# Written-out last attention steps with three sends each, and the first expert tile issued ahead of the last one on TensorE

## The chip, the core and the metric

One core of one Trainium2 chip runs the whole kernel. The metric is the device time of one execution in microseconds (us). One profiled execution shows the work of each engine: TensorE (PE), VectorE (DVE), ScalarE (ACT), GpSimd (POOL) and SyncE (SP), and the DMA queues.

## The reference

The input `x` has 32 batches of 256 tokens of 128 values. It is normalised, and two branches are added to it: causal attention with 16 heads of 8 (its result normalised with gamma and beta), and a mixture of 8 experts, of which each token uses the best two.

```
xn  = layernorm(x)
q, k, v = split(xn @ w_qkv)                       # 16 heads of 8
att = softmax(causal(q @ k.T / sqrt(8))) @ v
a   = layernorm(att @ w_proj + b_proj + xn) * gamma + beta
p   = softmax(xn @ Wr.T)                          # 8 experts, the top 2 kept
f   = sum over kept e of p[e] * (gelu(xn @ W1[e] + b1[e]) @ W2[e] + b2[e])
out = x + a + f
```

## The kernel before

**Order of the stages.** The kernel normalises all tokens and computes the router's logits, then runs attention batch by batch, then the experts over "slots" (token copies sorted by expert), then adds everything up. All engines have their own instruction stream, written by hand; they meet at semaphores.

**Attention** is a pipeline of 36 steps (0 to 35). Batch b is in stage PROJECT in step b (q and k, line 1096), MAXIMA in step b+1 (row maxima from scores, `m0` to `m11`, lines 1068 and 1072, reduced by VectorE at line 873), SOFT in step b+2 (scores `s0` to `s5`, lines 1054 and 1058; exponentials on ScalarE, line 630; the causal mask on GpSimd, line 537; then the first half of the value products `o0`, line 1089), FINISH in step b+3 (second half `o1`, also line 1089; transposes `oT0`, `oT1`, normalisation on VectorE, lines 880 and 882; output projection `proj`, line 1134; `x2` and its statistics, lines 898 to 907; the power instruction on GpSimd, line 567) and LAST in step b+4 (`last`, lines 913 and 920). The list `USES` fixes the order inside a step for every engine; a matmul result waits for its bank to be emptied. `o0` needs the masks of `s0` to `s2`, `o1` of the next step those of all six. Steps 0 to 3 are written out, a loop of two steps per turn runs steps 4 to 29, and steps 30 to 35 are written out again.

**Routing.** VectorE picks the experts (`picks`) after step 0 and computes each token's slot (`places`) after step 1, as a chain of 57 instructions that each wait for the one before; the last 16 (lines 848 to 862) pack the expert of every slot tile into integers. TensorE (scores of step 2) and GpSimd wait for all 57.

**Sends.** From step 2 on GpSimd scatters the 64 token tiles to their slots in DRAM (`x_slots`), two per step, after `m0` and after `s2`. A send (`send_tile`, lines 515 to 529) copies the record and the two slot columns, waits for ScalarE's copy of the tokens, and issues two indirect DMAs (line 528).

**Weights.** The 8 pieces of W1 and W2 are loaded in steps 31 to 34, two per step, and each is split into a high half (ScalarE, line 677) and a low half (VectorE, line 940). They lie over `xnT_all`, which the projections of the last batches still read. After its last step VectorE makes the bias halves (lines 945 to 948).

**Experts.** 72 tiles of 256 slots: SyncE loads a tile (line 450) once all sends have landed; TensorE transposes it (line 1179); ScalarE copies the high half (line 702), VectorE the low half (line 973); twelve products of the first layer (line 1202); gelu (line 687), halves (lines 693, 958, 960); second layer (lines 1186 and 1193) two tiles later; ScalarE weights the result (line 714) and GpSimd scatters it (line 578). TensorE starts with the first tile when every bank of the attention is empty, all pieces are split and the bias halves are there (lines 1164 to 1167).

Of the kernel before, what the change touches and what calls it, by code (L numbers as in the profile page):

```python
# [10 lines left out]
ALU = mybir.AluOpType  # L11
# [3 lines left out]
P = 128  # L15


def attention_and_moe(nc, x, w_qkv, w_proj, b_proj, gamma, beta, w_router, w1, b1, w2, b2, out):
# [23 lines left out]
    with ctx:  # L42
# [67 lines left out]
        past = probs[:, 4, 0:NS * E].rearrange("p (t e) -> p t e", e=E)  # L110
# [28 lines left out]
        fill = sb("fill", [P, NS * S // P // 16, SW])  # L139
        send = sb("send", [P, 2, 2, SW])  # L140
# [69 lines left out]
        route_counts = sem("route_counts")  # L210
        send_rows_ready = sem("send_rows_ready")
# [41 lines left out]

        SCORES = [(0, (0,)), (0, (1,)), (1, (0, 1)), (0, (2,)), (0, (3,)), (1, (2, 3))]
# [43 lines left out]
        def steps(eng, step, after=((), ())):  # L298

            first_whole = STAGES - 1  # L300
            count = (B - 1 - first_whole) // 2 * 2
            for s in range(first_whole):
                step(s, s % 2)
                for other in after[s] if s < len(after) else ():
                    other()
            with eng.Fori(0, count // 2) as i:
                for k in range(2):
                    step(i * 2 + (first_whole + k), k)
            for s in range(first_whole + count, B + STAGES - 1):
                step(s, s % 2)  # L310

# [7 lines left out]
        def tiles(eng, step, load=True):  # L319

            experts = experts_of(eng, 0) if load else None
            for s in range(UNROLL):
                step(s, s, experts)
            with eng.Fori(0, NS // UNROLL - 1) as i:
                experts = experts_of(eng, i + 1) if load else None
                for k in range(UNROLL):
                    step(i * UNROLL + (UNROLL + k), k, experts)
            experts = experts_of(eng, NS // UNROLL) if load else None
            step(NS, 0, experts)
            step(NS + 1, 1, experts)  # L330
# [7 lines left out]
        def pieces(s):  # L338


            first_piece = 2 * (s - (B - 1)) if isinstance(s, int) else PIECES
            return range(first_piece, first_piece + 2) if 0 <= first_piece < PIECES else ()
# [10 lines left out]
        ROUTE_DONE = 57  # L353
# [13 lines left out]
        def _(sp):  # L367
# [72 lines left out]
            for u in range(2):  # L440
                sp.wait_ge(sent[u], 32 * (NT // 2))

# [21 lines left out]
        def _(pool):  # L464
# [50 lines left out]
            def send_tile(t, u):  # L515


# [5 lines left out]
                pool.tensor_copy(send_i[:, u, :], slot_i[:, bass.ds(t, 1), :].rearrange("p a d -> p (a d)")).then_inc(send_ready, 1)  # L523
                pool.wait_ge(send_rows_ready, t + 1)
                pool.wait_ge(send_ready, t * 2 + 2)
                pool.nop(nofuse=True)
                for c in range(2):
                    pool.indirect_dma_start(out=x_slots, out_offset=bass.IndirectOffsetOnAxis(ap=send_i[:, u, c:c + 1], axis=0),  # L528
                                            in_=send[:, u, c, :], in_offset=None).then_inc(sent[u], 16)
# [21 lines left out]
            def step(s, par):  # L551
# [3 lines left out]
                for _, what, stage_ in USES:  # L555
                    if what[0] == "s" and what != "shift" and has(s, SOFT):
                        mask(s, int(what[1:]))
                    if what in SEND_AFTER and has(s, SEND):
                        u = SEND_AFTER.index(what)
                        send_tile(s * 2 + (u - 2 * SEND), u)  # L560
                    if what == SUM_AFTER and has(s, FINISH):
                        sums(s)
# [22 lines left out]
        def _(act):  # L585
# [60 lines left out]
            def step(s, par):  # L646
                for _, what, stage_ in USES:
# [24 lines left out]
                    if what in SEND_AFTER and has(s, SEND):  # L672
                        u = SEND_AFTER.index(what)
                        copy_send(s * 2 + (u - 2 * SEND), u)
# [3 lines left out]

            steps(act, step, after=((exp_of_logits,),))

            act.wait_ge(expert_weights, 32)
# [13 lines left out]
            def tile(s, k, experts):  # L695
# [4 lines left out]
                if first(s):  # L700
                    act.wait_ge(xg_T_filled, s + 1)
                    act.activation(xgT[:, par, 0, :], bank[("misc", "maxA")[par]][:, 0:S], ACT.Copy).then_inc(xg_T_high, 1)
# [14 lines left out]
            tiles(act, tile)  # L717
# [8 lines left out]
        def _(dve):  # L726
# [99 lines left out]
            def places():  # L826
# [21 lines left out]
                then(V.tensor_tensor(past[:, :, :], tile_start[:, :].rearrange("p (t o) -> p t o", o=1).to_broadcast([P, NS, E]),  # L848
                                     over_tiles(ends[:, :], NS), ALU.is_ge))
                then(V.tensor_reduce(expert[:, :], past[:, :, :], axis=AX.X, op=ALU.add))  # L850
                then(V.tensor_scalar(padded_experts[:, 2:2 + NS], expert[:, :], float(E - 1), None, ALU.min))
                for j in range(FIELDS):
                    u, place = divmod(j, FIELDS // 2)
                    field = padded_experts[:, j:j + UNROLL * (RUNS - 1) + 1:UNROLL]
                    if place == 0:
                        then(V.tensor_copy(packed[:, u, :], field))
                    else:
                        then(V.scalar_tensor_tensor(out=packed[:, u, :], in0=field, scalar=float(1 << BITS * place), in1=packed[:, u, :],
                                                    op0=ALU.mult, op1=ALU.add))
                then(V.tensor_copy(packed_i[:, :, :], packed[:, :, :]))  # L860
                then(V.tensor_scalar(packed_i[:, 1, :], packed_i[:, 1, :], BITS * FIELDS // 2, None, ALU.logical_shift_left))
                then(V.tensor_tensor(packed_i[:, 0, :], packed_i[:, 0, :], packed_i[:, 1, :], ALU.bitwise_or))
                assert route_count == ROUTE_DONE, route_count

# [58 lines left out]
            def step(s, par):  # L923
                for _, what, stage_ in USES:
# [8 lines left out]
                    elif what == "proj":  # L933
                        add_and_measure(s)
                    if what == LAST_AFTER and has(s, LAST):
                        last(s)
                for i in pieces(s):

                    dve.wait_ge(piece_high, i + 1)
                    V.tensor_tensor(part_of(i, 1), piece[i % 2], part_of(i, 0), ALU.subtract).then_inc(piece_low, 1)  # L940

            steps(dve, step, after=((picks,), (places,)))

            dve.wait_ge(expert_weights, 32)
            V.memset(b2_parts[:, :, :], 0.0).then_inc(b2_ready, 1)
            V.tensor_copy(b2_high[0:2, :, :], b2_twice[:, :, :]).then_inc(b2_ready, 1)
            dve.wait_ge(b2_ready, 2)
            V.scalar_tensor_tensor(out=b2_parts[0:2, :, :], in0=b2_high[0:2, :, :], scalar=minus_row[:, :], in1=b2_twice[:, :, :],
                                   op0=ALU.mult, op1=ALU.add).then_inc(b2_ready, 1)
# [13 lines left out]
            def tile(s, k, experts):  # L963
                quad = k % 4
                par = quad % 2
                if first(s):
# [6 lines left out]
                    V.tensor_tensor(xgT[:, par, 1, :], bank[("misc", "maxA")[par]][:, 0:S], xgT[:, par, 0, :], ALU.subtract).then_inc(xg_T_ready, 1)  # L973
# [5 lines left out]
            tiles(dve, tile, load=False)  # L979
# [11 lines left out]
        def _(pe):  # L991
# [170 lines left out]
            steps(pe, step, after=((), (count_picks,)))  # L1162

            for name in filled:
                pe.wait_ge(emptied[name], B * sum(n == name for n, _, _ in USES))
            pe.wait_ge(piece_low, PIECES)
            pe.wait_ge(b2_ready, 3)
            PRODUCTS = ((0, 0), (0, 1), (1, 0))

            def tile(s, k, experts):  # L1170
# [3 lines left out]
                if first(s):  # L1174
# [3 lines left out]
                    for t in range(2):  # L1178
                        last = nc.tensor.transpose(bank[("misc", "maxA")[par]][:, P * t:P * (t + 1)], xg[:, quad, t, 0:D], ident[:, :])  # L1179
# [27 lines left out]
            tiles(pe, tile)  # L1207
# [25 lines left out]
```

## Time and profile before

| | us |
|---|---|
| three runs | 862.18 to 866.63, median 864.94 |
| the profiled execution | 864.86 |
| its span | 863.1 |
| TensorE busy | 702.6 (81%) |
| VectorE busy | 667.5 (77%) |
| ScalarE busy | 553.1 (64%) |
| GpSimd busy | 551.7 (64%) |

The rows further down show the groups' lines as the views give them. A timeline row has the start in us from the span's start, the busy time, engine, line of the code, operation, what it writes and reads, how many instructions are merged, and in brackets how long its engine sat idle before it and what ended that. A row by stretch has the stretch, its length, the busy time (and count of instructions) of PE, PEld (weight loads), DVE, ACT and POOL, the granted clock, the DMA share and GB/s. `PEclk` is the granted clock of TensorE as a share of 2.4 GHz; 0.5 is its lower level, 1.2 GHz.

### The profile page before, as it was taken

To read this page: it belongs to the slowest core of one execution; us is meant where nothing else is said; L and a number is where in the kernel's file an instruction comes from. 1 tells how busy PE (TensorE), PEld (TensorE's weight loads), DVE (VectorE), ACT (ScalarE), POOL (GpSimd) and SP (SyncE) were. 2 spreads that over 40 slices of the span, in tenths; PEclk is the share of its full clock that TensorE was granted. 3 is DMA by queue.
4 is the path that set the end of the run, shared out by engine and by line. 5 is a ranking of instruction groups with operands and counts; after the bars stand their busy time and mean duration, and the time that the engine had idled before them with its cause. 6 is when DMAs were issued, how large, how long until landed. Compare 5 with 4: busy or idle time off the path is not lost. (4 is left out here: it accounts for less than half of the span.)

```text
span 863.1 us, 26078 instructions
## 1 busy us (share of the span) xinstructions
PE 702.6 (81%) x7698; PEld 524.5 (61%) x7700; DVE 667.5 (77%) x1570; ACT 553.1 (64%) x1125; POOL 551.7 (64%) x724
## 2 busy tenths in 40 slices
PE   0553399999999999999999998648999999999900
PEld 0332266666666666666666665327888898888800
DVE  5857877888888888888898888655777777777745
ACT  0571075767676767676766666627989999999800
POOL 6410067777877878787878777742767776667710
PEclk9986799999999999999999999957999999999955
DMA  8913032323232232323232324221332333323189
GB/s 264 395 4 122 25 106 74 112 75 109 86 101 89 95 105 82 104 80 104 80 105 80 107 78 128 65 79 48 85 84 80 86 86 83 83 80 83 56 258 337
DMA packets 107092, 92.85 MB, mean 108 GB/s; under 512 B 16554, under 2 KB 89394, under 8 KB 107060
## 3 DMA queue, kind: packets, MB, share of 16 engines
q1 hardware_dynamic: 89300, 69.82, 26.2%
q0 software_dynamic: 8704, 17.97, 6.5%
q10 hardware_dynamic: 9056, 4.66, 1.8%
q8 instruction: 17, 0.28, 0.1%
q14 instruction: 15, 0.12, 0.0%
HBM read 43.63 MB, written 48.51 MB: 107 GB/s over the span
## 5 line engine op out<-in xcount | busy, mean ns | idle before, releaser
L578 POOL DMA_INDIRECT parts_dram<-o_T,dest x144 | 161.1, 1118 | 84.5 <-issue 48.4
L630 ACT ACTIVATE probs<-wide 128x1024 f32<-128x1024 f32 x192 | 188.7, 1018 | 32.6 <-PE wide L1058 16.8
L528 POOL DMA_INDIRECT x_slots<-send,send_i x128 | 128.3, 1003 | 71.7 <-POOL send_i L523 40.9
L537 POOL TENSOR_SCALAR_AFFINE_SELECT probs<-probs 128x512 f32<-128x512 f32 (+1 forms) x192 | 146.6, 788 | 26.3 <-ACT probs L630 25.8
L873 DVE TENSOR_REDUCE shift<-bank_maxA 128x2 f32<-128x512 f32 (+1 forms) x192 | 132.0, 687 | 11.3 <-PE bank_maxA L1072 7.7
L873 DVE TENSOR_REDUCE shift<-bank_maxB 128x2 f32<-128x512 f32 (+1 forms) x192 | 131.5, 685 | 4.2
L687 ACT ACTIVATE probs<-wide,b_all 128x256 f32<-128x256 f32 x288 | 121.4, 478 | 15.7 <-PE wide L1202 9.4
L1089 PE MATMUL bank_head<-probs,v_aug 128*32 128x256 f32 (+1 forms) x2048 | 98.4, 333 | 23.6 <-POOL probs L537 23.6
L1202 PE MATMUL wide<-lgT,xnT_all 128*128 128x256 f16 x864 | 109.3, 277 | 3.0 <-DVE lgT L973 3.0
L960 DVE TENSOR_TENSOR probs<-probs 128x512 f16<-128x512 f32 x144 | 99.8, 693 | 4.9 <-ACT probs L693 1.1
L1068 PE MATMUL bank_maxA<-k_cat,q_diag 128*128 128x128 f16 (+1 forms) x512 | 75.4, 250 | 29.8 <-DVE shift L873 18.5
L1089 PEld LDWEIGHTS bank_head<-probs,v_aug 128*32 128x32 f32 x2048 | 59.2, 111 | 64.7 <-issue 22.0
L1202 PEld LDWEIGHTS wide<-lgT,xnT_all 128*128 x864 | 78.9, 99 | 15.5 <-issue 4.1
L662 ACT ACTIVATE o_T<-bank_head 128x512 f32<-128x512 f32 x64 | 38.2, 597 | 67.9 <-PE bank_head L1089 67.9
L1054 PE MATMUL wide<-q_diag,k_cat 128*128 128x512 f16 x256 | 75.8, 379 | 0.0
L1068 PE MATMUL bank_maxB<-k_cat,q_diag 128*128 128x256 f16 (+1 forms) x512 | 74.7, 249 | 0.5 <-DVE shift L873 0.2
L1068 PEld LDWEIGHTS bank_maxA<-k_cat,q_diag 128*128 128x128 f16 x512 | 38.2, 98 | 52.4 <-DVE shift L873 26.8
L1068 PEld LDWEIGHTS bank_maxB<-k_cat,q_diag 128*128 128x128 f16 x512 | 42.0, 98 | 31.0 <-DVE shift L873 12.1
L1072 PE MATMUL bank_maxA<-mask,ident 128*128 128x256 f16 (+1 forms) x192 | 59.8, 312 | 0.0
L1072 PE MATMUL bank_maxB<-mask,ident 128*128 128x256 f16 (+1 forms) x192 | 59.8, 311 | 0.0
L1193 PE MATMUL bank_head<-xnT_all,probs 128*128 x864 | 55.5, 220 | 0.0
L1193 PE MATMUL bank_maxB<-xnT_all,probs 128*128 x864 | 55.1, 219 | 0.2 <-DVE probs L960 0.2
(172 smaller groups left out, 1315.7 us busy)
## 6 DMA issues: line engine op xcount, KB each, us to landing
qk_rows<-split SPq DMA_DIRECT2D x32, 512.0 KB, 3.2
x_slots<-fill SPq DMA_DIRECT2D x16, 585.0 KB, 8.1
fill<-x_slots SPq DMA_DIRECT2D x72, 130.0 KB
q_diag<-qk_rows SPq DMA_DIRECT2D x256, 32.0 KB
k_cat<-qk_rows SPq DMA_DIRECT2D x64, 128.0 KB
xn_all<-parts_dram SPq DMA_DIRECT2D x8, 1024.0 KB, 11.8
out<-x_all ACTq DMA_DIRECT2D x8, 512.0 KB, 9.6
parts_dram<-o_T,dest POOLq DMA_INDIRECT x144
```

What stands on the lines that cost most here:

```text
L528: pool.indirect_dma_start(out=x_slots, out_offset=bass.IndirectOffsetOnAxis(ap=send_i[:, u, c:c + 1], axis=0), in_=send[:, u, c, :], in_of ...
L537: pool.affine_select(out=part, in_=part, compare_op=ALU.is_ge, fill=0.0, base=0, pattern=[[0, n], [1, P]], channel_multiplier=-1).then_inc ...
L578: pool.indirect_dma_start(out=parts_dram, out_offset=bass.IndirectOffsetOnAxis(ap=dest[:, of, t:t + 1].bitcast(U32), axis=0), in_=y[:, of ...
L630: act.activation(probs[:, u, :], ps[:, :], ACT.Exp, scale=SCALE).then_inc(empty, 1)
L687: act.activation(hT[:, par, c, :], wide[par][:, S * c:S * (c + 1)], ACT.Gelu, bias=b1_all[:, bass.ds(e, 1), c:c + 1].rearrange("p a b -> p ...
L873: V.tensor_reduce(dst, ps[:, :].rearrange("p (j k) -> p j k", j=nh), axis=AX.X, op=ALU.max, negate=True).then_inc(empty, 1)
L960: V.tensor_tensor(hT_parts[:, par, 1, cs, :], hT[:, par, cs, :], hT_parts[:, par, 0, cs, :], ALU.subtract).then_inc(h_parts_ready, 1)
L1068: M(ps[:, keys * n_:keys * (n_ + 1)], q_diag[:, 1 - par, g, j, P * qt:P * (qt + 1)], k_cat[:, 1 - par, g, 0:keys], start=(n_ == 0), stop=F ...
L1072: M(dst, ident16[:, :], mask16[:, :].rearrange("p (o k) -> p o k", o=1).to_broadcast([P, nh, P]), start=False, stop=True, skip_group_check ...
L1089: last = M(dst, v_aug[:, of, kt, J * g + j, :], p_, start=(kt == 0), stop=(kt == 1), skip_group_check=True)
L1193: last = M(results[:, D * t:D * (t + 1)], hT_parts[:, par, hp, c, P * t:P * (t + 1)], w2_parts[:, wp_, bass.ds(e_2, 1), c, :].rearrange("p ...
L1202: last = M(wide[par][:, S * c:S * (c + 1)], w1_parts[:, wp_, bass.ds(e_1, 1), P * c:P * (c + 1)].rearrange("p a d -> p (a d)"), xgT[:, par ...
```

## The change

- The loop ends at step 23; steps 24 to 35 are written out (`TAIL = 24`).
- From step 24 on three token tiles are sent per step, after `m0`, `s1` and `s3`, so that the last one goes out in step 30; the written-out sends take their slots directly and don't copy them.
- The weight pieces are taken one per step, in steps 24 to 30, and the last in step 32; a low half is made one step later than the high half, ahead of the output projection's sum.
- The 16 instructions that pack the experts leave the chain of routing (57 becomes 41) and run on VectorE at the end of step 32, behind the bias halves, which move there too. Their scratch tile moves into `fill`, so the first tile's load now waits for them.
- Ahead of step 34 each engine does its part of the first slot tile: transposes, halves and first layer. The banks of the transposes change places (`maxA` for even tiles, `misc` for odd ones).

```diff
+        past = fill[:, :, :].rearrange("p r d -> p (r d)")[:, 0:NS * E].rearrange("p (t e) -> p t e", e=E)
...
+        TAIL = 24
+        TAIL_TILE = 2 * (TAIL - SEND)
+        TAIL_SENDS = ("m0", "s1", "s3")
...
-            count = (B - 1 - first_whole) // 2 * 2
+            count = TAIL - first_whole
...
+                if s == B + 2 and first_tile:
+                    experts = first_tile()
...
-            first_piece = 2 * (s - (B - 1)) if isinstance(s, int) else PIECES
...
+            if not isinstance(s, int):
...
+            return [i for i in range(PIECES) if s == TAIL + i + (i == PIECES - 1)]
...
+        def sends(s, what):
...
+            if not isinstance(s, int) or s < TAIL:
+                return [s * 2 + (u - 2 * SEND) for u in range(2) if SEND_AFTER[u] == what and has(s, SEND)]
+            return [t for u in range(3) for t in (TAIL_TILE + 3 * (s - TAIL) + u,) if TAIL_SENDS[u] == what and t < NT]
...
-        ROUTE_DONE = 57
+        EXPERTS_PACKED = 16
+        ROUTE_DONE = 41
...
+            sp.wait_ge(packing, EXPERTS_PACKED)
...
-                pool.tensor_copy(send_i[:, u, :], slot_i[:, bass.ds(t, 1), :].rearrange("p a d -> p (a d)")).then_inc(send_ready, 1)
+                if not still:
+                    pool.tensor_copy(send_i[:, u, :], slot_i[:, bass.ds(t, 1), :].rearrange("p a d -> p (a d)")).then_inc(send_ready, 1)
...
-                pool.wait_ge(send_ready, t * 2 + 2)
+                pool.wait_ge(send_ready, TAIL_TILE + t + 1 if still else t * 2 + 2)
...
+                    index = slot_i[:, t, c:c + 1] if still else send_i[:, u, c:c + 1]
...
+                    for t in sends(s, what):
+                        send_tile(t, t % 2 if isinstance(t, int) else SEND_AFTER.index(what))
...
-            steps(act, step, after=((exp_of_logits,),))
...
-            act.wait_ge(expert_weights, 32)
...
-            tiles(act, tile)
+            def first_tile():
+                act.wait_ge(expert_weights, 32)
+                act.wait_ge(packing, EXPERTS_PACKED)
+                experts = experts_of(act, 0)
+                tile(0, 0, experts)
...
+            experts = steps(act, step, after=((exp_of_logits,),), first_tile=first_tile)
+            tiles(act, tile, experts=experts, begun=1)
...
-                then(V.tensor_tensor(past[:, :, :], tile_start[:, :].rearrange("p (t o) -> p t o", o=1).to_broadcast([P, NS, E]),
...
+            def pack_experts():
...
+                dve.wait_ge(slots_filled, 256)
+                then_pack(V.tensor_tensor(past[:, :, :], tile_start[:, :].rearrange("p (t o) -> p t o", o=1).to_broadcast([P, NS, E]),
...
-                then(V.tensor_reduce(expert[:, :], past[:, :, :], axis=AX.X, op=ALU.add))
...
+                then_pack(V.tensor_reduce(expert[:, :], past[:, :, :], axis=AX.X, op=ALU.add))
...
-                assert route_count == ROUTE_DONE, route_count
...
+                assert packing_count == EXPERTS_PACKED, packing_count
...
+                        for i in pieces(s - 1) if isinstance(s, int) else ():
+                            low_piece(i)
...
-                for i in pieces(s):
...
-                    dve.wait_ge(piece_high, i + 1)
-                    V.tensor_tensor(part_of(i, 1), piece[i % 2], part_of(i, 0), ALU.subtract).then_inc(piece_low, 1)
...
-            steps(dve, step, after=((picks,), (places,)))
...
-            dve.wait_ge(expert_weights, 32)
-            V.memset(b2_parts[:, :, :], 0.0).then_inc(b2_ready, 1)
...
+                if isinstance(s, int) and s == B:
+                    split_b2()
+                    pack_experts()
...
+            def split_b2():
+                dve.wait_ge(rows_stored, 16 * B)
+                dve.wait_ge(expert_weights, 32)
+                V.memset(b2_parts[:, :, :], 0.0).then_inc(b2_ready, 1)
...
-            tiles(dve, tile, load=False)
+            steps(dve, step, after=((picks,), (places,)), first_tile=lambda: tile(0, 0, None))
+            tiles(dve, tile, load=False, begun=1)
...
-            steps(pe, step, after=((), (count_picks,)))
...
-            for name in filled:
-                pe.wait_ge(emptied[name], B * sum(n == name for n, _, _ in USES))
-            pe.wait_ge(piece_low, PIECES)
-            pe.wait_ge(b2_ready, 3)
...
-                        last = nc.tensor.transpose(bank[("misc", "maxA")[par]][:, P * t:P * (t + 1)], xg[:, quad, t, 0:D], ident[:, :])
+                        last = nc.tensor.transpose(bank[("maxA", "misc")[par]][:, P * t:P * (t + 1)], xg[:, quad, t, 0:D], ident[:, :])
...
-            tiles(pe, tile)
+            def first_tile():
+                all_emptied(("maxA", "wide0"))
+                pe.wait_ge(piece_low, PIECES)
+                pe.wait_ge(b2_ready, 3)
+                pe.wait_ge(packing, EXPERTS_PACKED)
+                experts = experts_of(pe, 0)
+                tile(0, 0, experts)
...
+            experts = steps(pe, step, after=((), (count_picks,)), first_tile=first_tile)
+            all_emptied(filled)
+            tiles(pe, tile, experts=experts, begun=1)
```

## Rows read from the trace of the kernel before

**Rows 1.** Busy time by stretch: length, PE, PEld, DVE, ACT, POOL, PEclk, DMA, GB/s
```profile
417.54:502.65 85.11, 82.20 (x864) 55.97 (x865) 74.09 (x169) 57.26 (x91) 67.16 (x103) 1.00 0.29 93
502.65:532.20 29.55, 26.55 (x284) 18.37 (x285) 25.07 (x57) 19.91 (x31) 22.32 (x35) 1.00 0.28 91
532.20:550.10 17.90, 12.33 (x133) 8.12 (x134) 13.95 (x29) 10.53 (x16) 12.65 (x18) 1.00 0.30 90
550.10:565.61 15.51, 9.61 (x91) 5.06 (x91) 7.70 (x17) 9.40 (x14) 12.80 (x18) 0.89 0.29 87
565.61:592.76 27.15, 13.24 (x78) 8.69 (x79) 14.22 (x35) 8.26 (x15) 5.01 (x4) 0.51 0.25 68
```

**Rows 2.** Waits, 140 to 500 us; columns: us in total, times, longest us
```profile
POOL x_slots L528 <- issue: 15.5, 51, 0.3
PE bank_head L1089 <- POOL probs L537: 11.1, 25, 0.5
```

**Rows 3.** Timeline of GpSimd over one steady step
```profile
422.40 0.64 POOL L537 TENSOR_SCALAR_AFFINE_SELECT probs<-probs 128x512 f32<-128x512 f32 x1 [0.67 <-ACT probs L630]
426.01 0.18 POOL L521 COPY send<-record 128x4 int32 x1
426.13 0.17 POOL L523 COPY send_i<-slot_i 128x2 uint32 x1
429.37 2.27 POOL L537 TENSOR_SCALAR_AFFINE_SELECT probs<-probs 128x512 f32<-128x512 f32 x3
436.55 0.64 POOL L537 TENSOR_SCALAR_AFFINE_SELECT probs<-probs 128x512 f32<-128x512 f32 x1 [0.67 <-ACT probs L630]
```

**Rows 4.** Timeline of GpSimd in step 30, behind the loop
```profile
507.61 0.97 POOL L528 DMA_INDIRECT x_slots<-send,send_i  x1 [2.14 <-ACT probs L630]
```

**Rows 5.** Timeline of VectorE and TensorE early in the kernel
```profile
100.71 0.76 DVE L848 TENSOR_TENSOR probs<-tile_start,ends 128x576 f32<-128x576 f32 x1
105.19 0.69 DVE L873 TENSOR_REDUCE shift<-bank_maxA 128x4 f32<-128x512 f32 x1
105.94 0.61 PE L1068 MATMUL bank_maxA<-k_cat,q_diag 128*128 128x256 f16 x2 [12.53 <-DVE shift L873]
```

**Rows 6.** Timeline of TensorE and VectorE in a steady step
```profile
417.54 1.51 PE L1089 MATMUL bank_head<-probs,v_aug 128*32 128x256 f32 x32 [0.46 <-POOL probs L537]
429.71 0.42 DVE L898 TENSOR_TENSOR x<-bank_head,xpb 128x256 f32<-128x256 f32 x1 [1.22 <-PE bank_head L1134]
```

**Rows 7.** Timeline of VectorE and GpSimd: a low half, and the power instruction with and without it
```profile
431.75 0.73 POOL L567 TENSOR_TENSOR rstd<-mv,half 128x2 f32<-128x2 f32 x1
532.00 1.21 DVE L940 TENSOR_TENSOR xnT_all<-stage,xnT_all 128x1024 f16<-128x1024 f32 x1
532.17 1.63 POOL L567 TENSOR_TENSOR rstd<-mv,half 128x2 f32<-128x2 f32 x1
```

**Rows 8.** Timeline of TensorE in step 32
```profile
540.62 0.40 PE L1068 MATMUL bank_maxA<-k_cat,q_diag 128*128 128x128 f16 x4 [1.99 <-DMA k_cat<-qk_rows]
```

**Rows 9.** Timeline of VectorE and TensorE, step 33 to the first tile
```profile
553.07 0.26 DVE L880 RECIPROCAL rden<-bank_misc 128x16 f32<-128x16 f32 x1 [0.83 <-PE bank_misc L1111]
559.57 2.79 PE L1089 MATMUL bank_head<-probs,v_aug 128*32 128x256 f32 x32 [3.23 <-POOL probs L537]
574.58 0.42 DVE L898 TENSOR_TENSOR x<-bank_head,xpb 128x256 f32<-128x256 f32 x1 [1.49 <-PE bank_head L1134]
579.45 0.48 DVE L945 MEMSET split<- 128x512 uint32 x1
580.50 1.27 DVE L948 SCALAR_TENSOR_TENSOR split<-split,minus_row,b_twice 2x1024 f16<-2x1024 f16 x1
582.78 0.68 PE L1179 MATMUL bank_misc<-ident,fill 128*128 128x128 f32 x2 [8.23 <-DVE split L948]
584.68 2.74 PE L1202 MATMUL wide<-lgT,xnT_all 128*128 128x256 f16 x12 [1.22 <-DVE lgT L973]
```

## What the change does to the time: a prediction

> **What bounds the kernel now.** I cut the span at the moments when TensorE starts `o1`, the second half of a batch's value products (line 1089, the first one in a step that waits for GpSimd). "o1(24)" is that moment in step 24. The busy times by stretch [rows 1] show five stages around the change: steps 24 to 29 take 85.11 us, 14.18 each, at the full clock (2.4 GHz, granted 1.00); steps 30 and 31 together 29.55; step 32 takes 17.90, step 33 takes 15.51, and from o1(34) to the first product of the second layer 27.15 pass, there at a mean grant of 0.51, almost all at 1.2 GHz. The first question is what sets 14.18. The busy shares say TensorE (82.20 of 85.11), but the table of waits of the steady part has one wait of TensorE alone: for GpSimd's mask, 25 times, 0.5 us each [rows 2]. So I read GpSimd's timeline [rows 3]. Its first mask of a step waits 0.67 us for ScalarE's exponentials; from there (422.40) it runs without a pause to the end of the sixth mask (429.37 + 2.27 = 431.64), with one send of a token tile in between (426.01 to 429.37, 3.36 us). TensorE then starts o1, makes the next scores, ScalarE their exponentials, and GpSimd begins again at 436.55. 9.24 + 4.91 = 14.15 us: the step is a closed ring, GpSimd's window of masks and then a leg over TensorE and ScalarE. The other send, before the first mask, lies beside that leg and has 0.67 us to spare. The trace confirms that lateness in this ring is paid in full: at the exit of the loop, in step 30, a descriptor instruction started 2.14 us after the one before it instead of 0.30 [rows 2, 4]. Less the spare 0.67 the 1.84 are 1.17 us, and steps 30 and 31 together are 29.55 - 28.36 = 1.19 us over two steady ones.
>
> **The change, part by part.**
>
> *Route.* The 16 instructions that pack the experts leave the early chain of VectorE. They ran from 100.71 to 105.19 while TensorE stood still for 12.53 us behind them [rows 5]: **-4.48 us**, all on the path; what is late next is VectorE itself, which goes straight on with the maxima.
>
> *Three sends a step in steps 24 to 29.* Steps 24 to 29 send three tiles instead of two, step 30 sends two, steps 31 to 33 none (20 tiles either way). The first send stays beside the leg. The second and third both lie between masks (behind `s1` and `s3`), inside the ring. A send costs 3.36; the written-out ones leave out the copy of the slots, 426.13 - 426.01 = 0.12, so 3.24. The window grows from 9.24 to 9.24 - 3.36 + 2 x 3.24 = 12.36, the ring to 12.36 + 4.91 = 17.27. That is 3.12 more per step, six steps: **+18.7 us**. Nothing else is as long: TensorE's work is 82.20 / 6 = 13.7 us a step, and the send beside the leg still fits its 4.91. ScalarE's third copy for a send and its half of a weight piece lie in its idle time (85.11 - 57.26 over six steps, 4.6 us each) [rows 1]. SyncE issues one piece per step instead of two, ahead of the key loads, in a time in which TensorE waits for masks anyway.
>
> *Loop exit.* It moves from step 30 to step 24 and still meets the ring: **+1.2** there (0 to 1.2), and 1.2 less in step 30.
>
> *Low halves of the weight pieces.* One per step, 1.21 us, on VectorE ahead of the output projection, where it idles 1.22 us in a steady step [rows 6]. VectorE is thus covered; GpSimd is not. Where such an instruction ran at 532.00, GpSimd's small power instruction took 1.63 us in place of 0.73 [rows 7]. In steps 25 to 30 the low half falls beside masks of the ring. One instruction of GpSimd lost 0.90; a mask may lose the whole 1.21, or nothing if it starts first. I take 0.6 in each of six steps, **+3.6** (0 to 7.3). The Trainium skill's page "SBUF — State Buffer", section "SBUF: two separate sides", says that a VectorE instruction with two SBUF inputs and a GpSimd instruction that reads SBUF exclude each other, whichever starts first, for the whole instruction. By that the term would be up to 7.3 and the total 878.4; the row bears out that one waits for the other, but not that all of it is lost each time.
>
> *Steps 30 and 31.* Step 30 has one send in the ring, as before, step 31 none. Without GpSimd the bound is VectorE: 14.15 less its 1.22 idle [rows 6] is 12.93, + 1.21 for the piece = 14.14. Together 28.3 against 29.55: **-1.3**, nearly all of it the loop exit.
>
> *Step 32.* Before, pieces on VectorE and SyncE made it 17.90; TensorE waited 1.99 for keys behind two pieces [rows 8]. After, with no send and no low half, TensorE's path without its 0.5 us wait for the mask [rows 2] is left, 14.15 - 0.5 = 13.65. One piece is still loaded ahead of the keys, 0 to 2.0; I take 0.65. 14.3 against 17.90: **-3.6** (-4.3 to -2.3).
>
> *Step 33 to the second layer.* At the end of step 32 VectorE now makes the bias halves, 2.32 us (579.45 to 581.77) [rows 9], and the 16 packing instructions, 4.48 [rows 5]: 6.8 us. The cover is thin: behind them wait the normalisations of step 33, and behind these TensorE's second transposes, the scores `s3` and all that follows. The first normalisation was at 553.07, 2.97 after o1(33); now at about 7.4, so 4.4 later. Against that, `o0` no longer waits 3.23 for a mask behind a send [rows 9]. Net 4.4 - 3.2 = +1.2. The new wait for the packing holds the tile loads on SyncE's queue and, on TensorE and ScalarE, all of step 34; it ends long before `proj` of step 33 and costs nothing itself. Then the first tile stands ahead of o1(34), in series: the register load of the experts, about 1.0 (581.77 to 582.78), and transposes, ScalarE's and VectorE's halves and twelve products, 582.78 to 584.68 + 2.74 = 4.64 [rows 9]. The clock had fallen to 1.2 GHz after that 3.23 us pause: 32 products took 2.79, against 1.51 in the steady step [rows 6, 9]. Now VectorE causes a pause of about 4 us earlier in the step, so I take these at 1.2 GHz too. o1(34) comes 15.5 + 1.2 + 5.6 = 22.3 after o1(33). What was behind it shrinks: before, two low halves, `last`, the bias halves and two first layers stood ahead of the second layer, 27.15. After, x2 ends 9.4 after o1(34) (574.58 + 0.42 - 565.61), then tile 1's transposes to its products (4.64), 1.3 for VectorE's measure and `last` ahead of its half, and tile 2's transposes 0.6: 16.0. Sum 22.3 + 16.0 = 38.3 against 15.51 + 27.15 = 42.66: **-4.3**. Bounds: at 2.4 GHz throughout, the stage is 7 us shorter, -11.3; with the packing slowed by its neighbours, -2.
>
> **Sum** against the profiled execution's own 864.86 us (span 863.1 and 1.76 around it; the median of three, 864.94, is the same): -4.48 + 18.7 + 1.2 + 3.6 - 1.3 - 3.6 - 4.3 = +9.8, **874.7 us**.
>
> **The rivals.** *The third send is hidden, and the kernel is faster.* The place is the ring in steps 24 to 29. If the scatter instructions could be issued while masks run, the terms 18.7 and 3.6 fall away: 864.86 - 4.48 + 1.2 - 1.3 - 3.6 - 4.3 = 852.4. With the low halves as above it decides once the extra send costs under 0.8 us a step, (4.3 + 0.5) / 6 (up to 2.2 the change stays within 0.5%). For it: GpSimd is busy only 67.16 of 85.11 [rows 1]. Against it: the loop exit was paid at full price, and the pauses of 0.3 us between the two scatters of a send [rows 2] come with every send. Chance 0.10. *The transition pays it back.* The clock holds in steps 33 and 34 (-7) and the low halves cost GpSimd nothing (-3.6): 864.1, no change. Against it is the pause of 4 us in step 33. Chance 0.17. *The low half blocks a mask for its whole length*, 1.21 in each of six steps: 7.3 in place of 3.6, 878.4. Chance 0.10. This is what the rule of "SBUF — State Buffer" above would make of it. *The clock falls inside steps 24 to 29*, as TensorE now waits some 2.6 us before `o0` and 0.8 before o1. At 1.2 GHz `o0` takes 2.79 - 1.51 = 1.28 longer [rows 6, 9], and the last scores and the last mask come that much later: +1.2 a step, 882. Against it: step 32 was busy 12.33 of 17.90 and kept a grant of 1.00 [rows 1]. Chance 0.08.
>
> **How the numbers follow.** My forecast has 0.55, 874.7, in itself 869.5 to 879. The two costlier rivals lie on the same side. The range 866 to 883 takes these in with part of the transition rival, and leaves out the hidden send and the lower half of the transition rival, near 0.2. Faster by over 0.5% 0.10, within 0.5% 0.17, slower by over 0.5% 0.73; 0.5% is about what a measurement of this kernel can tell from no change.
>
> **What would show it.** In the profile after: o1(24) some 4.5 us earlier; six steps of about 17 us with TensorE waiting on the mask at `o0`, where now it waits only at `o1`; masks near 1.6 us beside a low half; step 32 near 14; TensorE standing before the second transposes of step 33 until VectorE has packed; tile 1's transposes right behind x2 of step 34. I am wrong if steps 24 to 29 stay under 15.5 us each, or if TensorE runs on at 2.4 GHz from step 33 into the tiles.

## The result, and the profile after

The changed kernel takes 879.77 us (median; 877.09 to 882.71) against 865.39 (862.11 to 867.92): ratio 1.0178, 95% interval 1.0156 to 1.0200. It is **slower**, by 1.6 to 2.0%. The profiled execution takes 878.5 us with a span of 876.8, 13.7 more than the span of before.

Busy time by stretch in the changed kernel (length, PE, PEld, DVE, ACT, POOL, granted clock, DMA share, GB/s), cut at the same moments as [rows 1] and at the first product of the second layer:

```profile
414.11:523.04 108.93, 86.87 (x864) 60.44 (x865) 90.78 (x174) 64.87 (x103) 82.59 (x109) 0.95 0.32 101
523.04:553.42 30.38, 26.68 (x285) 18.32 (x285) 27.96 (x59) 18.76 (x28) 17.92 (x24) 1.00 0.31 97
553.42:567.78 14.36, 12.17 (x133) 8.20 (x133) 11.68 (x28) 8.97 (x12) 6.89 (x10) 1.00 0.20 57
567.78:591.01 23.23, 15.60 (x104) 8.03 (x104) 13.85 (x37) 7.83 (x10) 9.58 (x12) 0.66 0.13 30
591.01:605.22 14.21, 8.33 (x65) 5.38 (x65) 6.77 (x25) 5.58 (x11) 0.73 (x1) 0.74 0.05 11
605.22:876.80 271.58, 220.20 (x2850) 201.05 (x2848) 188.32 (x438) 206.47 (x567) 160.40 (x144) 0.92 0.39 114
```

| stretch | before | after | change | forecast |
|---|---|---|---|---|
| start to o1(24) | 417.54 | 414.11 | -3.43 | -4.48 |
| steps 24 to 29 | 85.11 | 108.93 | +23.82 | +22.9 (18.7 + 1.2 + five low halves of 0.6) |
| steps 30 and 31 | 29.55 | 30.38 | +0.83 | -0.7 (-1.3 + one low half) |
| step 32 | 17.90 | 14.36 | -3.54 | -3.6 |
| step 33 | 15.51 | 23.23 | +7.72 | +6.8 |
| o1(34) to the second layer | 27.15 | 14.21 | -12.94 | -11.15 |
| second layer to the end | 270.34 | 271.58 | +1.24 | 0 |

*Steps 24 to 29.* Waits of TensorE there (us in total, times, longest), and then GpSimd's timeline over one of these steps:

```profile
PE bank_head L1134 <- POOL probs L559: 20.1, 11, 2.7
```
```profile
454.38 0.64 POOL L559 TENSOR_SCALAR_AFFINE_SELECT probs<-probs 128x512 f32<-128x512 f32 x1 [0.79 <-ACT probs L651]
457.90 1.00 POOL L550 DMA_INDIRECT x_slots<-send,slot_i  x1 [0.77 <-issue]
459.20 0.97 POOL L550 DMA_INDIRECT x_slots<-send,slot_i  x1 [0.31 <-ACT send L662]
460.18 1.75 POOL L559 TENSOR_SCALAR_AFFINE_SELECT probs<-probs 128x1024 f32<-128x1024 f32 x2
462.89 1.45 POOL L550 DMA_INDIRECT x_slots<-send,slot_i  x1 [0.77 <-issue]
464.64 0.97 POOL L550 DMA_INDIRECT x_slots<-send,slot_i  x1 [0.30 <-issue]
465.63 1.68 POOL L559 TENSOR_SCALAR_AFFINE_SELECT probs<-probs 128x512 f32<-128x512 f32 x2
...
490.44 0.96 POOL L550 DMA_INDIRECT x_slots<-send,slot_i  x1 [2.03 <-ACT probs L651]
```

The first mask still waits for ScalarE by 0.79, and from there to 465.63 + 1.68 = 467.31 GpSimd doesn't pause but for the steps of two sends: a window of 12.93, where 12.36 was forecast. TensorE pays it at `o0` (up to 2.74 each) and at o1. The last row is an extra loss in step 28 (19.18 us, against 17.93 in steps 25 and 26): the second scatter of a send starts 2.03 us after the first in place of 0.30, as in step 30 of the kernel before [rows 4]. No wait in the program stands between the two; the engine named merely ended last. It doesn't belong to the loop's exit: that is at step 24 here, where the second scatter follows after 0.30. In every profile of this case it is the 114th scatter of GpSimd, the second one of the 57th tile sent.

*VectorE* in a ring step, and at step 33, where it packs the experts; then four of these packing instructions in the kernel before; then three of the last four in step 33, with GpSimd's mask beside them:

```profile
462.26 1.21 DVE L983 TENSOR_TENSOR xnT_all<-stage_T,xnT_all 128x1024 f16<-128x1024 f32 x1
...
569.96 0.74 DVE L886 TENSOR_TENSOR fill<-tile_start,ends 128x576 f32<-128x576 f32 x1
571.97 2.14 DVE L896 SCALAR_TENSOR_TENSOR packed<-padded_experts,packed 128x10 f32<-128x10 f32 x4
574.73 1.61 DVE L896 SCALAR_TENSOR_TENSOR packed<-padded_experts,packed 128x10 f32<-128x10 f32 x4
577.00 0.26 DVE L918 RECIPROCAL rden<-bank_misc 128x16 f32<-128x16 f32 x1
```
```profile
102.73 0.79 DVE L858 SCALAR_TENSOR_TENSOR packed<-padded_experts,packed 128x10 f32<-128x10 f32 x4
```
```profile
574.63 1.08 POOL L559 TENSOR_SCALAR_AFFINE_SELECT probs<-probs 128x1024 f32<-128x1024 f32 x1
574.73 1.00 DVE L896 SCALAR_TENSOR_TENSOR packed<-padded_experts,packed 128x10 f32<-128x10 f32 x1
575.77 0.38 DVE L896 SCALAR_TENSOR_TENSOR packed<-padded_experts,packed 128x10 f32<-128x10 f32 x2
```

The low half at 462.26 meets no mask but a scatter: that took 1.45 us, its neighbours 1.00. The packing lasts from 569.96 to 577.00, 7.04 us where it took 4.48 in [rows 5]. The longer time is a wait for GpSimd: the instruction at 574.73 ends at 575.73, GpSimd's mask at 575.71, and the next two, with GpSimd idle, take 0.38 together. Behind the packing stands the first normalisation, 9.22 after o1(33). TensorE at `o0` of step 30, in step 33, at the second layer, and (last two rows) early in the kernel:

```profile
534.93 1.51 PE L1134 MATMUL bank_head<-probs,v_aug 128*32 128x256 f32 x32 [1.85 <-POOL probs L559]
...
577.64 1.12 PE L1156 MATMUL bank_misc<-ident,o_T 128*128 128x128 f32 x4 [4.89 <-DVE o_n L920]
581.76 2.79 PE L1134 MATMUL bank_head<-probs,v_aug 128*32 128x256 f32 x32
605.22 1.90 PE L1235 MATMUL bank_head<-xnT_all,probs 128*128 x24
...
101.42 0.61 PE L1113 MATMUL bank_maxA<-k_cat,q_diag 128*128 128x256 f16 x2 [8.06 <-DVE shift L911]
135.16 0.40 PE L1113 MATMUL bank_maxA<-k_cat,q_diag 128*128 128x128 f16 x4 [1.19 <-DMA k_cat<-qk_rows]
```

In step 33 TensorE stood still for 4.89 us, and `o0` at 581.76 took 2.79, the duration at 1.2 GHz. Early on its pause is 8.06 in place of 12.53 [rows 5], 4.47 less.

### The profile page after: what moved, and what is told of

Its sections match the earlier page's. It is cut to its first block and busy times, and to the rows that moved or that the text cites. A ratio compares the mean times of both kernels' runs of the same rounds, so it can differ in the third digit from the quotient of the medians.

```text
span 876.8 us, 25634 instructions
## 1 busy us (share of the span) xinstructions
PE 709.5 (81%) x7698; PEld 528.5 (60%) x7700; DVE 679.4 (77%) x1570; ACT 554.1 (63%) x1125; POOL 548.8 (63%) x704
## 5 line engine op out<-in xcount | busy, mean ns | idle before, releaser
L1134 PE MATMUL bank_head<-probs,v_aug 128*32 128x256 f32 (+1 forms) x2048 | 100.8, 339 | 35.6 <-POOL probs L559 35.4
L550 POOL DMA_INDIRECT x_slots<-send,send_i x88 | 88.2, 1002 | 48.1 <-POOL send_i L544 31.5
L1134 PEld LDWEIGHTS bank_head<-probs,v_aug 128*32 128x32 f32 x2048 | 61.7, 112 | 77.1 <-issue 39.6
L1099 PE MATMUL wide<-q_diag,k_cat 128*128 128x512 f16 x256 | 77.6, 387 | 0.0
L550 POOL DMA_INDIRECT x_slots<-send,slot_i x40 | 43.2, 1079 | 23.3 <-issue 19.5
```

What stands on the lines that cost most here:

```text
L1134: last = M(dst, v_aug[:, of, kt, J * g + j, :], p_, start=(kt == 0), stop=(kt == 1), skip_group_check=True)
```

## The experiments

Each starts from the changed kernel and edits it as shown. All medians but one stand against 864.56 to 865.02 us of the kernel before, run beside them.

### Two sends per step

```diff
-            if not isinstance(s, int) or s < TAIL:
-                return [s * 2 + (u - 2 * SEND) for u in range(2) if SEND_AFTER[u] == what and has(s, SEND)]
-            return [t for u in range(3) for t in (TAIL_TILE + 3 * (s - TAIL) + u,) if TAIL_SENDS[u] == what and t < NT]
+            return [s * 2 + (u - 2 * SEND) for u in range(2) if SEND_AFTER[u] == what and has(s, SEND)]
```

> The changed kernel with one part undone: two sends a step (after m0 and s2) up to step 33, as before; everything else of the change stays. Ring theory (a second send between masks is paid in full): steps 24 to 29 fall from 108.9 us together to 85 to 88, steps 30 and 31 to about 29, step 33 grows a little by the sends that come back; the kernel takes 857 to 861 us, less than before the change. Rival (the written-out code, the piece loads or the low halves make steps 24 to 29 long): they stay above 16 us each and the time above 872.

863.65 us, ratio 0.9975 (0.9956 to 0.9995): a little above the range, and so is the stage. Steps 24 to 29, a scatter and the low half that met it in step 26, and the late scatter:

```profile
415.83:507.06 91.23, 82.20 (x864) 56.63 (x865) 85.16 (x174) 62.66 (x97) 72.31 (x91) 1.00 0.35 112
```
```profile
456.12 2.22 POOL L548 DMA_INDIRECT x_slots<-send,slot_i  x1 [0.30 <-issue]
...
456.28 1.22 DVE L981 TENSOR_TENSOR xnT_all<-stage_T,xnT_all 128x1024 f16<-128x1024 f32 x1
...
511.88 0.97 POOL L548 DMA_INDIRECT x_slots<-send,slot_i  x1 [2.02 <-ACT probs L649]
```

Without the third send the stage is 108.93 - 91.23 = 17.7 us shorter, more than the whole loss of 14.4. 91.23 is still 6.12 over before: four of the steps are 15.35 instead of 14.18, 1.17 each. There the low half holds a scatter up for its whole length (2.22 - 1.00 = 1.22). Here the loop ends at step 24 too, and the late scatter stands in step 30, again as the 114th.

The Trainium skill's page "SBUF — State Buffer", section "SBUF: two separate sides", tells in its box "The 'DVE blocks DMA' trap (SWDGE)" that GpSimd can't write the descriptors of its DMAs while VectorE runs an operation in a 2-port mode, such as an f32 copy within SBUF. Here VectorE's operation is a subtraction of two tensors, and the rows show a like loss for it, 1.22 us.

### Without the low halves

```diff
-                V.tensor_tensor(part_of(i, 1), piece[i % 2], part_of(i, 0), ALU.subtract)
+                V.tensor_tensor(part_of(i, 1)[:, 0:8], piece[i % 2][:, 0:8], part_of(i, 0)[:, 0:8], ALU.subtract)
...
+                    act.activation(part_of(i, 1), piece[i % 2], ACT.Copy, scale=0.0)
```

> The changed kernel with VectorE's low halves cut to 8 of 1024 columns; ScalarE writes zeros in their place (so the low halves of the expert weights are left out). If a low half holds up GpSimd's scatter by 0.46 to 0.72 us in each of steps 25 to 29: those steps fall from 17.9 to 18.2 to about 17.4, the kernel by 2.5 to 4 us, to 876 to 877. If the low halves cost nothing: within 1 us of 879.8. If they are what makes the steps long: below 870.

876.53 us (1.0148; 1.0104 to 1.0193). The interval overlaps that of the changed kernel, so the times alone don't show a saving. Steps 24 to 29 take 106.70 in its one profile, 2.2 less, or 0.45 on average in each of the five steps with a low half; 0.6 was forecast. Other profiles with the changed kernel's code in these steps took 109.70 and 110.84, so this size is uncertain. The scatters bear it out: where a low half stood they now take 1.00 (at 461.60), in the changed kernel 1.45 to 1.72.

### The packing spread over steps 24 to 31

`pack_experts` only lists the 16 instructions, and `pack_some` issues two of them, ahead of the output projection's sum.

```diff
                     split_b2()
-                    pack_experts()
...
                             low_piece(i)
+                        if isinstance(s, int) and 24 <= s < 32:
+                            if s == 24:
+                                pack_experts()
+                            pack_some()
```

> The changed kernel with the 16 packing instructions spread over steps 24 to 31, two a step on VectorE beside the output projection, where it waits; the bias halves stay at the end of step 32. If the packing makes the pause in step 33: from the o1 of step 33 to that of step 34 it falls from 23.2 us to 17 to 19, and the kernel by 4 to 6, to 874 to 876. If the first tile in series is all of it: step 33 stays above 22 and the time within 1 us of 879.8.

871.83 us (1.0074; 1.0044 to 1.0105), 7.9 less than the changed kernel and more than was expected. Step 33, and o1(34) to the second layer:

```profile
569.18:583.52 14.34, 10.29 (x104) 5.88 (x104) 9.14 (x21) 7.62 (x10) 10.55 (x12) 0.97 0.20 49
583.52:599.09 15.57, 9.75 (x65) 6.14 (x65) 6.78 (x25) 5.57 (x11) 0.73 (x1) 0.61 0.03 9
```

Step 33 falls from 23.23 to 14.34, more than the packing's 7.04: without the pause the grant stays at 0.97 in it, against 0.66.

### The second send outside the ring

```diff
-        TAIL_SENDS = ("m0", "s1", "s3")
+        TAIL_SENDS = ("m0", "m2", "s3")
```

> The changed kernel with its second send moved from behind s1 to behind m2, so that two of the three sends lie ahead of the first mask, outside the masks, and one inside. The number of sends a step is the same. Ring theory: window 9.1 + two sends and the power instruction 7.3 = 16.4 a step, some 0.5 more for the low half, against 17.3 to 18: steps 24 to 29 together 100 to 102, step 30 with no send between masks about 14.2, the kernel 869 to 873. If only the number of sends counts: within 1.5 us of 879.8.

872.72 us (1.0088; 1.0055 to 1.0121); the stage took 105.78 and step 30 15.49, both more than expected. Three of its steps (25 to 27), and GpSimd's rows in one:

```profile
430.69:482.45 51.76, 41.25 (x433) 28.78 (x434) 44.15 (x91) 32.38 (x51) 41.95 (x55) 1.00 0.35 107
```
```profile
447.95 0.73 POOL L588 TENSOR_TENSOR rstd<-mv,half 128x2 f32<-128x2 f32 x1
...
455.16 0.64 POOL L559 TENSOR_SCALAR_AFFINE_SELECT probs<-probs 128x512 f32<-128x512 f32 x1
...
465.14 0.73 POOL L588 TENSOR_TENSOR rstd<-mv,half 128x2 f32<-128x2 f32 x1
```

The first mask (455.16) no longer waits for ScalarE, and from one power instruction to the next, 17.19 us, GpSimd has only the pauses of its sends. In these 17.19 us is one scatter that a low half lengthened from 1.00 to 1.72. With three sends GpSimd's own work fills a step of some 17.2 us even with one of them out of the ring, so that saves little.

### The second send behind s2

```diff
-        TAIL_SENDS = ("m0", "s1", "s3")
+        TAIL_SENDS = ("m0", "s2", "s3")
```

> The changed kernel with the second send of a written-out step moved by one place, from behind s1 to behind s2, where the loop has its one. It tests why steps 30 and 31 came out longer than forecast (30.38 us where 28.3 was forecast). My theory: in the changed kernel that send stands ahead of the mask of s2, for which o0 waits; in steps 24 to 29 o0 being late costs nothing more, as GpSimd's window sets the step, but in step 30 o0 is late and holds up the last scores. Then steps 24 to 29 stay at 106 to 110 together, TensorE's 2.7 us waits at o0 go below 1 and come again at o1, and step 30 falls from 16.58 to about 14.8: 876 to 879. Rival: step 30 is long for another reason (it is the last one behind a late step 29), then it stays above 16 and the time at 879 to 881. Second rival: the late o0 also lengthens each of the steps 24 to 29, then these fall by 0.5 us or more each and the time is below 876.

889.27 us (1.0287; 1.0264 to 1.0310): all three expectations missed. The wait at `o0` did go, but it came again at o1 in one piece. Steps 24 to 29, TensorE at o1(26), and GpSimd's first mask behind it:

```profile
414.20:531.48 117.28, 88.92 (x865) 60.57 (x866) 79.38 (x177) 64.54 (x103) 84.73 (x109) 0.90 0.32 101
```
```profile
450.26 2.79 PE L1134 MATMUL bank_head<-probs,v_aug 128*32 128x256 f32 x32 [4.86 <-POOL probs L559]
```
```profile
456.72 0.63 POOL L559 TENSOR_SCALAR_AFFINE_SELECT probs<-probs 128x512 f32<-128x512 f32 x1 [2.65 <-ACT probs L651]
```

The waits at `o0` and o1 have become a single one of 4.86. Behind it o1 takes 2.79, the duration at 1.2 GHz, and the first mask waits 2.65 for its exponentials instead of 0.79. Two causes add up. The second scatter of the send ahead of `s2` now meets the low half for its whole length (2.21 us, against 1.45 to 1.72 in the changed kernel), so that step 25 takes 18.60 at a grant of 1.00. From step 26 on the grant is 0.83 to 0.92 and a step takes 20.1 to 20.5. The second is the rival "the clock falls inside steps 24 to 29"; in the changed kernel, where the wait stands in two parts, these steps have a grant of 0.90 to 1.00.

### The same in step 30 alone

```diff
-            return [t for u in range(3) for t in (TAIL_TILE + 3 * (s - TAIL) + u,) if TAIL_SENDS[u] == what and t < NT]
+            return [t for u in range(3) for t in (TAIL_TILE + 3 * (s - TAIL) + u,) if ("m0", "s2" if s == 30 else "s1", "s3")[u] == what and t < NT]
```

> The changed kernel with the second send of step 30 alone behind s2 instead of behind s1 (steps 24 to 29 as in the changed kernel, 108.9 us). It tests again, without the pile-up of two sends, why step 30 took 16.58 us. My theory: its send ahead of the mask of s2 holds back o0 by 1.85 us, behind which the last two scores and their exponentials wait; with the send behind s2 step 30 takes 14.8 to 15.4, with o0 waiting under 0.5. Rival: step 30 is long for what the step before left it, then it stays within 0.4 of 16.58.

One run, 882.86 us (867.41 for the kernel before, beside it). Step 30 took 16.89 (527.69 to 544.58), so it didn't get shorter. `o0` no longer waits, as my theory had it, but two rows took the place of that wait:

```profile
527.69 2.14 PE L1134 MATMUL bank_head<-probs,v_aug 128*32 128x256 f32 x32 [2.35 <-POOL probs L559]
538.33 1.51 PE L1134 MATMUL bank_head<-probs,v_aug 128*32 128x256 f32 x32
```
```profile
539.93 2.22 POOL L550 DMA_INDIRECT x_slots<-send,slot_i  x1 [0.30 <-issue]
```

`o0` came 10.64 after o1 instead of the steady 9.11, behind an o1 that was slow after a wait of 2.35, and the send now meets the low half (2.22). 14.15 + 1.53 + 1.22 = 16.90. So the time stayed within the 0.4 us that the rival gave, and the slow o1 is what the step before left; the send's meeting with the low half was in neither forecast. What the step would take without either remains open. In the edit with the send behind `m2`, where both sends of step 30 stand ahead of the first mask, it took 15.49, 1.1 less than 16.58.

### The first tile behind the last step

```diff
-                if s == B + 2 and first_tile:
-                    experts = first_tile()
                 step(s, s % 2)
+            if first_tile:
+                experts = first_tile()
```

In the changed kernel:

> The changed kernel, but the first tile's transposes, halves and first layer stand behind the last attention step on every engine instead of ahead of step 34. My theory: the tile's work is in series on TensorE either way, so what o1(33) to o1(34) gives back (23.23 to about 18 us) comes again between o1(34) and the second layer (14.21 to 19 or 20): 876 to 881, no difference to the changed kernel's 879.8 that these runs can tell. Rival: the tile ahead fills time in which TensorE waits anyway, and without it the kernel is 4 us or more slower, 884 or above. Second rival: in its place the tile only delays the last step, and without it the kernel is 4 us or more faster, 875 or below.

884.86 us (1.0234; 1.0218 to 1.0250), 5.1 more than the changed kernel. Step 33, and o1(34) to the second layer:

```profile
569.70:589.37 19.67, 12.48 (x91) 5.92 (x92) 13.35 (x34) 7.40 (x9) 7.55 (x10) 0.74 0.12 29
589.37:610.07 20.70, 13.11 (x78) 8.64 (x79) 7.53 (x28) 5.85 (x12) 2.78 (x4) 0.52 0.05 13
```

Together 40.37 against 37.44: 2.9 us of the difference lie here, 2.3 between o1(24) and o1(33), which the edit doesn't touch and where profiles of the same code differ by as much (step 30 took 16.58 here and 18.21 there). So the time is that of the first rival, and its reason accounts for a little over half. With the packing spread as well:

> The changed kernel with the packing spread over steps 24 to 31 (871.8) and the first tile behind the last attention step. It measures the tile ahead where neither VectorE nor a late load holds it up. If the tile ahead fills waits of TensorE, this one is 4 us or more slower, 875.5 to 878; if it only changes places with the last step, 870 to 873.5.

873.72 us (1.0101; 1.0072 to 1.0129) against 871.83 with the tile ahead: just above the second range, and the intervals overlap. The two stages together are 30.58 against 29.91, 0.7 us. Where nothing holds step 33 up, the tile's work only changes places with the last step.

### Two sends and the packing spread

> The changed kernel with both costs taken out that the earlier runs found: two sends per step up to step 33 as before the change, and the 16 packing instructions spread two per step over steps 24 to 31. If the two costs are separate, the gain of the spreading in the changed kernel (879.8 to 871.8, 8 us) comes on top of the 863.7 of two sends: 854 to 857, faster than both kernels. If spreading only helped because VectorE had room under three sends a step, it costs 0.6 us in each of eight steps here and the sum is 858 to 862.

861.79 us, 0.9965 (0.9948 to 0.9982): the fastest kernel here that keeps its low halves, 3 us under before (the one with two sends and the packing in a block lies within its interval). Steps 24 to 29 took 92.91. It was expected at 854 to 857. The rival's range, 858 to 862, has the time, but not for its reason: steps 24 to 31 together grew by 1.4 us and not by 4.8. From o1(33) to the second layer 35.09 us pass, against 38.44 with the packing in a block: 3.4 less, where it was 7.5 with three sends. TensorE at the first tile, and the load it waits for:

```profile
569.97 0.69 PE L1229 MATMUL bank_maxA<-ident,fill 128*128 128x128 f32 x2 [4.64 <-DMA fill<-x_slots]
```
```profile
565.19 0.97 POOL L548 DMA_INDIRECT x_slots<-send,slot_i  x1 [0.30 <-issue]
...
567.73 21.78 SPq L468 DMA_DIRECT2D fill<-x_slots  x7
```

With two sends per step the last one goes out in step 33, and the tile ahead of step 34 waits 4.64 us for its data, about what the gain falls short by. So the third send has a purpose (it clears the way for the tile), but the steps get 17.7 longer for it. With the tile behind the last step:

> The same as the kernel with two sends and the packing spread, but the first tile behind the last attention step. If issuing the tile ahead gains what it is for, now that VectorE no longer holds step 33 up, this one is 3 us or more slower than its partner; if TensorE's work there is in series either way, the two are within 1.5 us.

862.80 us (0.9967; 0.9947 to 0.9986): the same. And without the low halves:

> The kernel with two sends and the packing spread, and the low halves of the weights left out: VectorE subtracts 8 of 1024 columns, and ScalarE writes zeros to the rest. It measures what the low halves still cost. If each costs the ring its whole length beside GpSimd (1.13 us a step in steps 25 to 29, one more in step 30, one in step 32), 6 to 8 us less than its partner; if VectorE's own time is the bound, so that packing instructions merely take their place, 0 to 3 us less.

856.29 us (0.9919; 0.9894 to 0.9943), 5.5 less than its partner, a little under the first range expected; o1(33) comes at 547.35 against 553.03, so the difference lies in the attention's steps: 2.3 in steps 24 to 29, where in step 29 TensorE now waits 1.91 for its keys instead, and 3.1 in steps 30 to 32.

## Why the forecast came out as it did

- **The direction and the main term held.** The ring of GpSimd's window and a leg over TensorE and ScalarE set the steps. In step 24, which has no low half, the third send cost 17.48 - 14.18 = 3.30 where 3.12 was forecast, 19.8 over six steps against 18.7. The low halves made up for it, some 2.2 there against 3.0. (The 17.7 between the two kernels is less than 19.8, as a low half costs more beside two sends.) The reading was incomplete in one point: it called the ring the only long thing, but GpSimd's own work, 17.19 a step with a low half, is as long (the send outside the ring).
- **Loop exit**: right in size by luck. The late scatter doesn't belong to the exit; it is the 114th in every profile. The third sends moved that one from step 30 to step 28, and so the loss did leave step 30 (forecast -1.2) and came into steps 24 to 29 (+1.25 in step 28, forecast +1.2). Why it is late remains open.
- **Route**, -4.48, came out at -3.43. TensorE's early pause shrank by the full 4.47; keys came late two steps on (1.19 at 135.16). But o1(24) stands anywhere from 413.16 to 416.85 in the twelve profiles without the packing in the chain, so the term is known only to some 2 us.
- **Low halves**: the place was wrong. They hold up not masks but the scatters of a send: some 0.45 a step beside three sends, 1.17 beside two, and there nearly the whole length that the rival gave to a mask.
- **Steps 30 and 31 are the step that failed**: "Step 30 has one send in the ring, as before" counted the sends and not their place. That send now stands ahead of the mask of `s2`; `o0` waited 1.85 for it (534.93) and came 11.89 after o1 instead of 9.11, and step 30 took 16.58. Without a send between the masks it took 15.49; with the send behind `s2` other waits came. That points to some 1.1 for the place; the rest was not settled. Against -0.7 the stretch gave +0.83.
- **Step 32**: -3.6 forecast, -3.54 measured.
- **Step 33**: the mechanism was right (packing ahead of the normalisations, a pause, the clock at its lower level), but the packing was mis-sized: 4.48 forecast, 7.04 measured, as its instructions waited for GpSimd's. The first normalisation came 9.22 after o1(33) instead of 7.4, and o1(34) 23.23 instead of 22.3. The spread version shows what this place cost: 7.9 us.
- **o1(34) to the second layer**: 16.0 forecast, 14.21 measured; the grant was 0.74 there and not the lower level throughout.
- **The clock in steps 24 to 29** fell in part (grant 0.95), at little cost: steps 25 and 26 both took 17.93, at a grant of 1.00 and of 0.90. So the rival's +1.2 a step did not come here; with one wait of 4.86 the grant fell further and a step took 20.1 to 20.5.

The forecast of 874.7 missed the profiled 878.5 by 3.8: route +1.05, steps 24 to 29 +0.92, 30 and 31 +1.53, step 33 +0.92, the transition -1.79 and +1.24 from the second layer to the end, which no step named and which these runs don't explain. Part of that sum is luck: misses of both signs offset each other.

## What to carry to other kernels

Work moved into a stage is priced by the resource that closes that stage's loop, here GpSimd's window between TensorE's products, and by that engine's total over the step; six steps of 3 us can't be bought back by a tile worth 0.7 to 2.9. A chain taken off an early path is free only where its new place has slack: here sixteen small instructions in one block cost more at the end than they had saved at the start, and spread out they lengthened steps 24 to 29 by 1.7 us in all with two sends (92.91 against 91.23), and by 0.5 with three (109.39 against 108.93), which is within what profiles of one code differ by. Look at where a wait falls as well as how long it is, since two of up to 2.7 and 1.7 us a step left a grant of 0.95 over steps 24 to 29 here, and one of 4.86 left 0.90.

## What the runs showed of the hardware that was not expected

- A VectorE instruction that subtracts two tensors (128x1024, 1.21 us) delays the issue of GpSimd's indirect DMA: 1.00 becomes 1.45 to 2.22 us. In the changed kernel and the one with two sends the scatter ends 0.84 to 0.88 us behind the low half, whether it began shortly before it or up to 0.6 us into it.
- It works the other way too: four dependent instructions on 128x10 values took 2.14 and 1.61 us beside GpSimd's masks and sums, and 0.79 without them. The one at 574.73 ends 0.02 us behind GpSimd's mask.
- One scatter starts 2.02 to 2.14 us after its twin instead of 0.30, with no wait in the program between the two. It is the 114th of GpSimd's indirect DMAs in all thirteen profiles, whether that falls in step 28 or 30 and whether the code behind the loop starts at step 24 or at step 30. So here it goes by the count and not by the loop's exit; the cause is open.
